# Replicating the expert mask through DRAM instead of through TensorE, with a newly computed engine order

**Profile.** The page is one execution under the profiler, slowest core; times in us unless marked ns, Lnnn a source line. Parts: engine busy times, 40 slices in busy tenths (PEclk is TensorE's granted clock), DMA queues, the critical chain, the costliest instruction groups (busy, mean ns, idle before and its releaser), DMA issues.

```text
span 188.7 us, 3050 instructions
## 1 busy us (share of the span) xinstructions
PE 165.9 (88%) x970; PEld 97.6 (52%) x970; DVE 130.4 (69%) x440; ACT 108.7 (58%) x178; POOL 88.8 (47%) x117
## 2 busy tenths in 40 slices
PE   0769969988868499999999999999999999999961
PEld 0768957978656399334754343666233523232210
DVE  0557866987789869969977886576895179251731
ACT  2041331107167835998696768797767666776530
POOL 6598294825559666374036445021844026500541
PEclk9978795599999957999999999999999999999996
DMA  5998000000000000000000001000001000010001
GB/s 161 402 433 283 3 2 0 0 0 5 0 2 0 0 0 0 5 0 0 3 0 0 3 2 28 0 3 0 0 0 30 3 0 0 2 28 3 0 0 28
DMA packets 4815, 6.75 MB, mean 36 GB/s; under 512 B 2240, under 2 KB 4288, under 8 KB 4672
## 3 DMA queue, kind: packets, MB, share of 16 engines
q1 hardware_dynamic: 4656, 6.23, 9.0%
q10 hardware_dynamic: 144, 0.33, 0.7%
HBM read 6.04 MB, written 0.52 MB: 35 GB/s over the span
## 4 chain that ended last, share of the span: by engine, by line
PE 71%; DVE 15%; ACT 4%; DMA 3%; issue 3%; POOL 1%; POOLq 1%; ACTq 0%; DVEq 0%
PE Y L1087 18%; PE H L1021 10%; PE H L1022 8%; PE H L1235 6%; PE Tb L1198 5%; PE Tb L1178 4%; PE S L1157 4%; DMA x_taps<-in_xp_dram 3%; PE S L1053 3%; PE S L1166 2%; PE Ub L1029 2%; PE Ub L1147 2%; DVE yhat L801 1%; ACT xT L617 1%; PE S L1021 1%
## 5 line engine op out<-in xcount | busy, mean ns | idle before, releaser
L626 ACT ACTIVATE g_ring<-H,early,w_inv 128x512 f32<-128x512 f32 x72 | 54.1, 775 | 23.9 <-PE H L1022 15.1
L1087 PE MATMUL Y<-g_ring,late 128*64 128x512 f32 x144 | 38.3, 616 | 0.0
L1235 PE MATMUL H<-ones_mean 128*128 128x128 f32 x190 | 34.0, 339 | 4.6 <-POOLq L516 4.6
L539 POOL TENSOR_TENSOR rr<-vv,nhalf 128x4 f32<-128x4 f32 x16 | 16.5, 1035 | 41.2 <-DVE vv L971 26.8
L1235 PEld LDWEIGHTS H<-ones_mean 128*128 128x128 f32 x190 | 30.9, 248 | 5.7 <-POOLq L516 4.6
L552 POOL TENSOR_TENSOR zsum<-zsum,zt 128x512 f32<-128x512 f32 x16 | 20.3, 1269 | 19.4 <-DVE zt L850 19.0
L1021 PE MATMUL H<-xT,w_hi 128*128 128x512 f16 x72 | 27.6, 384 | 0.3 <-ACT g_ring L626 0.3
L1022 PE MATMUL H<-xT,w_lo 128*128 128x512 f16 x72 | 27.3, 379 | 0.0
L1021 PEld LDWEIGHTS H<-xT,w_hi 128*128 128x128 f16 x72 | 7.4, 103 | 21.2 <-issue 17.0
L850 DVE SCALAR_TENSOR_TENSOR zt<-Y,early,mbc 128x512 f32<-128x512 f32 x16 | 12.0, 751 | 6.4 <-PE Y L1087 5.6
L843 DVE COPY mbc<-S 128x512 f32<-128x512 f32 x16 | 11.0, 687 | 7.9 <-PE S L1053 7.9
(11 more groups left out here) (175 smaller groups left out, 293.4 us busy)
## 6 DMA issues: line engine op xcount, KB each, us to landing
x_taps<-in_xp_dram SPq DMA_DIRECT2D x4, 640.0 KB, 10.3
late<-in_late_dram SPq DMA_DIRECT2D x1, 1792.0 KB, 12.3
early<-in_early_dram SPq DMA_DIRECT2D x1, 647.0 KB, 8.1
scan<-in_scan_dram SPq DMA_DIRECT2D x1, 576.0 KB, 9.0
out_dram<-ot SPq DMA_DIRECT2D x4, 128.0 KB, 2.0
stem<-in_stem_dram ACTq DMA_DIRECT2D x1, 320.0 KB, 4.2
```

Of the source, the lines that this page charges most:

```text
L539: pool.tensor_tensor(out_ap, in_ap, exponent, ALU.pow).then_inc(s[done], 1)
L626: act.activation(g_ring[:, n % 4, :], H[:, n % 2, :], ACT.Gelu, bias=early[:, col:col + 1], scale=w_inv[:, 4:5] if shared else w_inv[:, 5: ...
L1087: ins = pe.matmul(Y[C * half:C * half + C, bank_, :], w, g_ring[:, (CHUNKS * g + n) % 4, :], start=opens, stop=(k == 0 or not opens), skip ...
L1235: pe.matmul(H[:, 0, 0:P], ones_mean[:, :], ones_mean[:, :], start=True, stop=True)
```

**Old kernel.**

- median of 3 runs: 193.42 us (191.96 to 193.91)
- the profiled execution: 190.52 us
- its span in the trace: 188.7 us
- mean granted TensorE clock: 0.928
- busy: TensorE, its weight loads: 165.9 us, 97.6 us
- busy: VectorE, ScalarE, GpSimd: 130.4, 108.7, 88.8 us
- chain of waits, share of the span: PE 71%, DVE 15%, ACT 4%, DMA 3%, issue 3%

**Reference program.**

```python
shared = gelu(x @ W1s + b1s) @ W2s + b2s
rw = softmax(x @ Wr, axis=-1)                       # 8 experts
topw, topi = top_k(rw, 2)
topw = topw / sum(topw, axis=-1)
mask = sum(one_hot(topi, 8) * topw[..., None], axis=-2)     # [token, expert]
h = gelu(einsum('bsd,edf->bsef', x, W1p) + b1p)     # every expert on every token
priv = einsum('bsef,efd->bsed', h, W2p) + b2p
routed = einsum('bsed,bse->bsd', priv, mask)
return shared + routed
```

**Patch.** The mask stays in float32 with 8 rows. Its transpose is stored to DRAM (16 KB), and four transfers read it back, each with two rows repeated 64 times, straight into the mask tile. The 16 selection products, the 16 copies, the float16 split and the selection matrix (512 columns of the `early` input) are gone. The store of a group's output is now issued after the mask transfers of the next group. The scheduler gets a fifth engine (`sp`), new durations, new priorities and some new constants, and so sets a new order on every engine.

```diff
-    ("dve", 4, 3.45, ["pool3"]), ("pool", 4, 1.0, ["dve4"]), ...
+    ("dve", 4, 4.91, ["pool3"]), ("pool", 4, 1.02, ["dve4"]), ...
...
-URGENT = {("conv", "pool", 0): 28, ("fold", "dve", 0): -6.4, ("fold", "pe", 0): -4.6, ("prep", "act", 4): -2.1,
+URGENT = {("conv", "pool", 0): 22.5, ("down", "act", 0): 35.2, ("down", "pe", 0): 0.1, ("fold", "dve", 0): -0.5,
...
-RANKED = 3.381
+RANKED = 1.763
-HOP = 0.15
+HOP = 0.05
+TAIL = {"pe": 0.16, "dve": 0.08, "act": 0.11, "pool": 0.0, "sp": 0.0}
+BEGIN = {"pe": 5.0, "act": 10.0, "dve": 10.7, "pool": 8.5, "sp": 10.0}
+TILED = 0.1
...
-        add("route", g, "dve", 3, 0.4, ("route", "pe", 3), ("spread", g - 1, "pe", PAIRS - 1))
+        add("route", g, "dve", 3, 0.45, ("route", "pe", 3), ("spread", g - 1, "sp", 0))
+        add("spread", g, "sp", 0, 2.2, ("route", "dve", 3), ("spread", g - 1, "sp", PAIRS))
         for j in range(PAIRS):
-            add("spread", g, "pe", j, 0.25, ("route", "dve", 3), ("sum", g - 1, "dve", j),
-                *([("spread", "pe", j - 1)] if j else []))
-            add("spread", g, "dve", j, 0.6, ("spread", "pe", j))
+            add("spread", g, "sp", j + 1, 3.0, ("spread", "sp", j), ("sum", g - 1, "dve", j))
...
-        maskT = sb("maskT", [16, TOK], F16)
+        maskT = sb("maskT", [E, TOK])
...
-            for g in range(GROUPS):
+            def spread(g):
+                sp.wait_ge(s["maskT"], g + 1)
+                for j in range(PAIRS if g > 0 else 0):
+                    sp.wait_ge(s[f"mbc{j}"], 16 * g)
+                sp.dma_start(mask_d, maskT[:, :]).then_inc(s["mask_out"], 16)
+                sp.wait_ge(s["mask_out"], 16 * (g + 1))
+                for j in range(PAIRS):
+                    if g > 0:
+                        sp.wait_ge(s["z"], PAIRS * (g - 1) + j + 1)
+                    src = bass.AP(mask_d.tensor, 2 * j * TOK, [[TOK, 2], [0, C], [1, TOK]])
+                    sp.dma_start(mbc[:, j, :], src).then_inc(s[f"mbc{j}"], 16)
+            def store(g):
                 sp.wait_ge(s["ot"], g + 1)
                 sp.dma_start(out[GB * g:GB * g + GB].rearrange("b t c -> t b c"), ot(g)[:, :, :]).then_inc(stored[g], 16)
+            spread(0)
+            for g in range(1, GROUPS):
+                spread(g)
+                store(g - 1)
+            store(GROUPS - 1)
...
-                    mchain.link(dve.tensor_tensor(mask[:, :, :], oh2[:, :, 0, :], oh2[:, :, 1, :], ALU.add))
-                    mchain.link(dve.tensor_copy(ms[:, :, 0, :], mask[:, :, :]))
-                    dve.tensor_tensor(ms[:, :, 1, :], mask[:, :, :], ms[:, :, 0, :], ALU.subtract).then_inc(s["ms"], 1)
+                    dve.tensor_tensor(mask[:, :, :], oh2[:, :, 0, :], oh2[:, :, 1, :], ALU.add).then_inc(s["mask"], 1)
...
-                    dve.tensor_copy(maskT[:, :], U16[0:16, 0:TOK]).then_inc(s["maskT"], 1)
-            def spread(g, j):
-                if g > 0:
-                    dve.wait_ge(s["z"], PAIRS * (g - 1) + j + 1)
-                dve.wait_ge(s["mbc_ps"], PAIRS * g + j + 1)
-                dve.tensor_copy(mbc[:, j, :], S[:, j % 2, :]).then_inc(s["mbc"], 1)
+                        dve.wait_ge(s["mask_out"], 16 * g)
+                    dve.tensor_copy(maskT[:, :], Ub[0:E, 0:TOK]).then_inc(s["maskT"], 1)
...
             def sum_pair(g, j):
                 dve.wait_ge(s["mm2"], STEPS * g + 3 + 2 * j)
-                dve.wait_ge(s["mbc"], PAIRS * g + j + 1)
+                dve.wait_ge(s[f"mbc{j}"], 16 * (g + 1))
...
-                        ins = pe.transpose(U16[0:16, P * b:P * b + P], ms[:, b, :, :].rearrange("p k e -> p (k e)"), ident16[:, :])
+                        ins = pe.transpose(Ub[0:E, P * b:P * b + P], mask[:, b, :], ident)
...
-            def spread(g, j):
-                take(f"S{j % 2}")
-                pe.wait_ge(s["maskT"], g + 1)
-                pe.matmul(S[:, j % 2, :], sel16[:, j, :], maskT[:, :], start=True, stop=True).then_inc(s["mbc_ps"], 1)
-                lend(f"S{j % 2}", "mbc", PAIRS * g + j + 1)
...
+    aps.append(nc.dram_tensor("mask_dram", (E, TOK), F32, kind="Internal").ap())
```

More of the change, by code:

```diff
@@ L82 @@
          ("stage", 14, "S1", "act", 15), ("stage", 15, "T", "dve", 15), ("stage", 16, "U", "act", 17),
-         ("route", 0, "T", "dve", 0), ("route", 3, "U", "dve", 3)] + [("spread", j, f"S{j % 2}", "dve", j) for j in range(PAIRS)]
-PREP = [("act", 0, 2.1, [("stage", "act", 1)]), ("dve", 0, 0.7, ["act0"]), ("pe", 0, 0.8, ["act0"]),
[4 rows of a table removed]
-        ("act", 5, 2.4, ["act4"])] + [("pool", 5 + k, 1.25, ["act5"] if k == 0 else [f"pool{4 + k}"]) for k in range(4)]
-URGENT = {("conv", "pool", 0): 28, ("fold", "dve", 0): -6.4, ("fold", "pe", 0): -4.6, ("prep", "act", 4): -2.1,
[L94 to L110, removed]
@@ new lines @@
+         ("route", 0, "T", "dve", 0), ("route", 3, "U", "dve", 3)]
+PREP = [("act", 0, 2.51, [("stage", "act", 1)]), ("dve", 0, 0.71, ["act0"]), ("pe", 0, 1.3, ["act0"]),
[4 rows of a table added]
+        ("act", 5, 2.39, ["act4"])] + [("pool", 5 + k, 1.25, ["act5"] if k == 0 else [f"pool{4 + k}"]) for k in range(4)]
+URGENT = {("conv", "pool", 0): 22.5, ("down", "act", 0): 35.2, ("down", "pe", 0): 0.1, ("fold", "dve", 0): -0.5,
+          ("fold", "pe", 0): 99.5, ("prep", "act", 0): -14.1, ("prep", "act", 1): -16.8, ("prep", "act", 4): 60.1,
+          ("prep", "act", 5): 24, ("prep", "dve", 0): 7, ("prep", "dve", 1): -7.7, ("prep", "dve", 2): 81.9,
+          ("prep", "dve", 3): 16.7, ("prep", "dve", 4): -1.6, ("prep", "dve", 6): 5.4, ("prep", "dve", 7): 5.5,
+          ("prep", "pe", 0): -5.3, ("prep", "pe", 1): -2.5, ("prep", "pe", 2): -0.2, ("prep", "pe", 3): 39.9,
+          ("prep", "pe", 4): 242.8, ("prep", "pool", 5): -1.7, ("prep", "pool", 6): 3.1, ("prep", "pool", 7): 27.4,
+          ("prep", "pool", 8): 69.3, ("route", "act", 1): 24.6, ("route", "dve", 0): -6.7, ("route", "dve", 2): -8.5,
+          ("route", "dve", 3): -12.3, ("route", "pe", 0): -6.1, ("route", "pe", 3): -8.2, ("spread", "sp", 0): 10.2,
+          ("stage", "act", 1): -3.3, ("stage", "act", 6): -5.6, ("stage", "act", 7): 18.4, ("stage", "act", 8): -4.6,
+          ("stage", "act", 9): -3.6, ("stage", "act", 10): -1.6, ("stage", "act", 11): -13.9,
+          ("stage", "act", 14): 12.6, ("stage", "act", 15): 2.9, ("stage", "act", 17): 0.2,
+          ("stage", "act", 20): 12.5, ("stage", "act", 21): 38.7, ("stage", "dve", 0): 7, ("stage", "dve", 1): -10.7,
+          ("stage", "dve", 2): -14.7, ("stage", "dve", 3): -4.1, ("stage", "dve", 4): -9.5,
+          ("stage", "dve", 5): -18.4, ("stage", "dve", 6): -20.8, ("stage", "dve", 9): -0.4,
+          ("stage", "dve", 10): -15.3, ("stage", "dve", 12): -17, ("stage", "dve", 13): -11.9,
+          ("stage", "dve", 15): 4.1, ("stage", "dve", 16): -2.1, ("stage", "dve", 19): -7.5,
+          ("stage", "dve", 20): -14.2, ("stage", "pe", 0): -8, ("stage", "pe", 2): 3.9, ("stage", "pe", 5): 2.8,
[4 rows of a table added]
+          ("stage", "pe", 22): -15, ("stage", "pool", 3): -9.9, ("stage", "pool", 4): -8.4,
+          ("stage", "pool", 5): -18.6, ("stage", "pool", 6): -10.3, ("stage", "pool", 8): -6.8,
+          ("stage", "pool", 12): 0.5, ("stage", "pool", 13): 1.8, ("stage", "pool", 14): 34.5,
+          ("stage", "pool", 15): -7.4, ("stage", "pool", 16): 20.8, ("sum", "dve", 0): 2.2, ("sum", "pool", 0): -0.3,
+          ("up", "act", 0): 524.3, ("up", "pe", 0): 0.1}
@@ L146, in tasks @@
         add("route", g, "act", 1, 0.1, ("route", "dve", 0))
-        add("route", g, "dve", 2, 1.25, ("route", "act", 1), ("route", g - 1, "pe", 3))
+        add("route", g, "dve", 2, 0.9, ("route", "act", 1), ("route", g - 1, "pe", 3))
         add("route", g, "pe", 3, 0.25, ("route", "dve", 2))
-        add("route", g, "dve", 3, 0.4, ("route", "pe", 3), ("spread", g - 1, "pe", PAIRS - 1))
+        add("route", g, "dve", 3, 0.45, ("route", "pe", 3), ("spread", g - 1, "sp", 0))
+        add("spread", g, "sp", 0, 2.2, ("route", "dve", 3), ("spread", g - 1, "sp", PAIRS))
         for j in range(PAIRS):
-            add("spread", g, "pe", j, 0.25, ("route", "dve", 3), ("sum", g - 1, "dve", j),
-                *([("spread", "pe", j - 1)] if j else []))
-            add("spread", g, "dve", j, 0.6, ("spread", "pe", j))
+            add("spread", g, "sp", j + 1, 3.0, ("spread", "sp", j), ("sum", g - 1, "dve", j))
         for n in range(CHUNKS):
@@ L171, in pair @@
                 return ("sum", g, engine, i) if i >= 0 else ("sum", g - 1, engine, i + PAIRS)
-            add("sum", g, "dve", j, 0.8, ("down", "pe", 2 * j + 2), ("spread", "dve", j), pair("pool", j - 2), pair("dve", j - 1))
+            add("sum", g, "dve", j, 0.8, ("down", "pe", 2 * j + 2), ("spread", "sp", j + 1), pair("pool", j - 2), pair("dve", j - 1))
             add("sum", g, "pool", j, 1.2, ("sum", "dve", j), ("down", "act", 0), pair("pool", j - 1))
@@ L203, in schedule @@
                     rank[a], changed = rank[turn] + length, True
-    loaded, warm = None, False
```

(53 more changed lines are left out.)

**Outcome.** The edit cost 15.8% of the run time.

The changed kernel took 222.5 us (median of 4 runs, 220.63 to 224.09); the kernel before took 192.69 us beside it. The ratio is 1.158, with a 95% interval of 1.151 to 1.166: 16% slower.

What follows compares the result with a forecast made beforehand. The prediction took TensorE to bound the kernel from 80 to 170 us: 193.4 - 5.1 (matmuls removed) + 0.5 (float32 transposes) - 1 (order and smaller input) = 187.8 us, range 181.5 to 193.0.

Steps and rivals of the forecast that it cites:

- TensorE bounds the stretch from 80 to 170 us: From 80 to 170 us TensorE is busy 29.45 to 30.00 of each 30 us; VectorE has 5 to 13 free.
- 16 products of 0.32 us: On TensorE, the 16 removed mask selection matmuls were to save 16 x 0.32 = 5.1 us.
- a group's four mask transposes grow by 0.12 us: On TensorE, float32 transposes take 0.44 us per four against 0.32 in float16; four groups pay 0.5 us.
- 4.6 us net: TensorE work taken off the path: 5.1 us of removed matmuls less 0.5 us for float32 transposes.
- the smaller input: Input load: counted together with the new order as a gain of 1 us.
- The step that failed: Mask's store and read: first pair some 4 to 5 us after the transposed mask, mostly hidden except in the last group.
- The adverse case: Expert steps on TensorE wait some 3 us per group for the mask: 12 us against 4.6 saved, about 200 us.
- The order, counted as part of 1 us: New engine order, the uncertain term: starting real products earlier, with the smaller input, gains 1 us.
- The fillers: Before the experts start near 78 us, TensorE's 190 fillers, 34.0 us, would partly turn into useful work.

**Why the prediction was wrong.**

**The main cause.** The kernel became 16% slower, 222.5 us against 192.7, because the four reads that bring each group's mask to all partitions run on 2 of the 16 DMA engines: the outermost count of their source (two rows, each repeated 64 times) is 2. Each read takes 5.2 us, one after another, so a group's four take some 21 us. With nothing changed but that each read is split into two of 64 rows, so that the outermost count is 64 for the same rows, bytes and engine order, the kernel took 185.2 us. Two runs that read other data in reads of the old size show that it was neither the smaller size nor the repeated rows: with 64 different rows and the count still 2 the kernel took 224.7 us at the same DMA share of 0.13; with the count raised to 16 (8 different rows) it took 184.6 us at a share of 0.69. The Trainium skill, page "DMA: Bandwidth & Descriptors", section "Why a DMA increments its semaphore by 16 and not by 1", says that a transfer gets the largest number of engines, up to 16, that divides the slowest count other than 1 of both its access patterns. The traces agree: 0.13 x 16 = 2.1 engines with the count 2, and a share of up to 1.01 with the count 16.

**How 5.2 us per read became 30 us over the kernel before, and 37 over the same kernel with quick reads.** In the changed kernel the group's end (the transposes of `fold`) needs the fourth sum, the fourth sum the fourth read, and the next group's mask stands behind that end in TensorE's fixed order: a loop from group to group. The chain of waits of the changed kernel shows one turn of it, and the ends of the four groups:

```profile
111.50 1.11 PE Y L1110 x4
...
119.24 0.45 PE Ub L1068 x4
119.72 0.69 DVE maskT L865
120.42 1.51 DMA mask_dram<-maskT
121.96 23.29 DMA mbc<-mask_dram x2
145.32 0.76 DVE zt L872
146.22 1.27 POOL zsum L583
147.53 0.71 PE Y L1110 x4
...
182.95 1.12 PE Y L1110 x4
...
216.35 1.13 PE Y L1110 x4
```

The chain of the kernel with each read split into two of 64 rows, with the same four ends and the mask transposes of its second and last group, and its busy time:

```profile
104.60 0.66 PE Y L1111 x4
...
109.99 0.44 PE Ub L1069 x4
...
134.43 0.66 PE Y L1111 x4
...
159.91 0.66 PE Y L1111 x4
...
162.55 0.44 PE Ub L1069 x4
...
179.73 0.75 PE Y L1111 x4
...
PE 158.2 (86%) x974; PEld 93.5 (51%) x974; DVE 120.1 (65%) x416; ACT 107.7 (59%) x177; POOL 89.4 (49%) x117
```

The first group ends 111.5 - 104.6 = 6.9 us later, and the three that follow take 36.0, 35.4 and 33.4 us against 29.8, 25.5 and 19.8: 6.9 + 6.2 + 9.9 + 13.6 = 36.6 us, where the spans differ by 220.9 - 183.9 = 37.0. In the turn shown, 23.3 us of the chain are the reads. From the store of a group's mask to its fourth sum 24.6 to 25.0 us pass in the changed kernel, and 13.8 to 21.0 with quick reads. TensorE still has work for 21.7 of the 23.3 us of the second group's reads, but for only 14.1 in the last group's (busy time by stretch, kernel after):

```profile
122.00:145.30 23.30, 21.70 (x136) 10.41 (x135) 11.47 (x32) 18.22 (x28) 8.82 (x11) 1.00 0.15 51
190.80:214.10 23.30, 14.09 (x51) 3.15 (x48) 2.25 (x3) 8.68 (x12) 3.79 (x3) 0.83 0.15 51
```

Of the 37.0 us, TensorE idles for 24.8 (220.9 - 170.4 = 50.5 us against 183.9 - 158.2 = 25.7). In the other 12.2 it is busy longer with the same 974 matmuls, at a mean granted clock of 0.866 in place of 0.944.

**Point by point.**

- That TensorE bounds the stretch from 80 to 170 us and VectorE does not: right for the kernel before, and again with quick reads, where TensorE is busy for 29.8 of the 30 us from 80 to 110. In the changed kernel TensorE waited 21.7 us before the ends of the groups.
- That 16 products of 0.32 us leave TensorE and a group's four mask transposes grow by 0.12 us, 4.6 us net: the four did take 0.44 us, but no run shows the gain alone. With the mask loaded once and no reads at all, in the new order, the kernel took 185.9 us, 6.9 less than the 192.9 before; that holds the products, the order and the smaller input together.
- The step that failed: that the first pair arrives "some 4 to 5 us" after the transposed mask, priced by the output store of 128 KB and 2.0 us, and that most of this stays hidden, so that the sum has no term for it. The first sum waited until 93.67 us, 9 us after the transposed mask was there at 84.64, and the fourth until 109.29 us, 24.6 us after it. The price was taken from a transfer whose outermost count is 128 partitions, for one of twice its size whose count is 2, and one read was priced where four follow one another. What the sum lacks is a term for the reads: 37 us, by the kernel with quick reads. With reads split into 64 rows the 4 to 5 us nearly holds: in the old order the first piece landed 4.8 to 6.2 us after the store was issued. The table that set the new order gives a read 3.0 us, which is what the reads of 64 rows took in the median; the order was made for quick reads.
- The adverse case, that TensorE stands some 3 us per group for the mask, 12 us in all and about 200 us: this mechanism is real, but it isn't what slowed the changed kernel. It shows when the products are merely taken out of the old order and the reads are quick: 205.3 us, with four waits of TensorE, 11.4 us together.
- The order, counted as part of 1 us: much too small for the new way of the mask. With reads of 64 rows the kernel took 205.3 us in the old order and 185.2 in the new. The new one transposes the mask earlier: the first group's at 80.03 us and the last one's at 162.55, where the kernel before did it at 94.03 and 172.04. How much of the 20 us that brings, no run separates. The fillers (matmuls whose results nobody reads), which a better order was to put to use, did not go: there were 190 of 34.0 us before and 210 of 32.4 us with quick reads.
- The 185.2 us with quick reads lie near the predicted 187.8, but that does not bear the sum out: in the order of before the new way of the mask did not stay hidden, as the 205.3 us show. The new way needs an order set for it; whether the new order would help the old way was not tried.

**What to carry to other kernels.**

Before pricing a transfer, look at the outermost count of its access patterns. Here a broadcast whose source was written as 2 x 64 rows kept 2 of 16 DMA engines busy, and either two transfers of 64 rows or a source of 16 x 8 rows moved the same bytes with many more (a share of up to 0.85 and 1.01). In the profile the sign was a DMA share that sat at a fixed low value, 0.13, while an engine waited for data. Count the transfers that follow one another, too, and not the first alone. When a step is moved to a path with longer latency, the order of the work may have to be set anew for it: here the same quick reads took 205.3 us in the order of before, 214.2 in an order computed with the old priorities, and 185.2 in the order set for them.

**What the runs showed of the hardware that was not expected.**

A slow transfer seems to hold up the engine that issues it: the issue of one read took 0.50 us at the least and 7.95 at the most with an outermost count of 2, against 0.45 and 1.66 with 64 rows, and 0.54 and 1.87 with the count 16 and reads of the old size. What is issued behind it on the same queue is late too: the output's store landed after 14.0 us (median of four) in the changed kernel and after 2.7 with reads of 64 rows.
